# Two-turn orders on ScalarE and VectorE, extra work dealt out anew, and a fixed place for VectorE's loop

**Trace summary.** One profiled execution on the slowest core, in us unless ns is written; L12 is line 12 of the kernel. 1 busy time (PEld: TensorE's weight loads), 2 busy tenths in 40 slices (PEclk: granted clock), 3 DMA queues, 4 the chain that ended last, 5 costly groups with the idle time before them and its releaser, 6 DMA issues.

```text
span 1427.0 us, 38829 instructions
## 1 busy us (share of the span) xinstructions
PE 1279.1 (90%) x11323; PEld 1093.3 (77%) x11331; DVE 1032.3 (72%) x4813; ACT 945.3 (66%) x3265; POOL 591.6 (41%) x913
## 2 busy tenths in 40 slices
PE   5799977889989898989898989898989898989997
PEld 4688766777878787878787878787878787878885
DVE  6977689677767676767676767676767676767774
ACT  4744476577767676767676767676767676767773
POOL 5722167244434343434343434343434343444432
PEclk9999999999999999999999999999999999999998
DMA  7000000000000000000000000000000000000000
GB/s 197 0 1 0 1 1 1 1 2 2 1 9 0 8 0 8 0 8 0 8 0 8 0 8 0 8 0 8 0 8 0 8 0 8 0 8 0 8 1 16
DMA packets 14366, 12.33 MB, mean 9 GB/s; under 512 B 710, under 2 KB 12523, under 8 KB 14059
## 3 DMA queue, kind: packets, MB, share of 16 engines
q1 hardware_dynamic: 14240, 11.19, 3.0%
q10 hardware_dynamic: 10, 0.00, 0.0%
HBM read 7.00 MB, written 4.19 MB: 8 GB/s over the span
## 4 chain that ended last, share of the span: by engine, by line
PE 41%; issue 20%; DVE 20%; ACT 15%; DMA 1%; POOL 1%; DVEq 1%; SPq 1%; ACTq 0%; POOLq 0%
ACT pr L762 11%; PE ps L1090 7%; PE ps L1064 6%; DVE neg_max L519 4%; DVE pT L534 4%; PE ps L1035 4%; DVE qk_lo L505 4%; DVE ps L519 3%; ACT qk_hi L747 3%; PE ps L1050 3%; PE ps L1037 2%; PE ps L1036 2%; PE ps L922 2%; PE ps L1081 2%; PE ps L944 2%
## 5 line engine op out<-in xcount | busy, mean ns | idle before, releaser
L762 ACT ACTIVATE pr<-ps,neg_max 128x128 f32<-128x128 f32 (+1 forms) x1024 | 429.5, 438 | 166.9 <-DVE neg_max L519 166.9
L325 POOL TENSOR_TENSOR pr<-pr,rinv 128x256 f32<-128x256 f32 x256 | 157.8, 616 | 674.5 <-DVE rinv L527 674.5
L519 DVE CUSTOM_DVE_ANT_0 ps<-ps,mask 128x128 f32<-128x128 f32 (+1 forms) x1024 | 329.3, 389 | 21.3 <-issue 20.1
L505 DVE TENSOR_TENSOR qk_lo<-ps,qk_hi 128x512 fp32r<-128x512 f32 x256 | 177.0, 691 | 185.1 <-ACT qk_hi L747 185.0
L327 POOL TENSOR_TENSOR pr<-pr,rinv 128x512 f32<-128x512 f32 x256 | 266.7, 1042 | 0.0
L1035 PE MATMUL ps<-x_hi,wqk_hi 128*128 128x256 f32 x512 | 173.6, 339 | 86.1 <-DVE qk_lo L505 85.9
L762 ACT ACTIVATION_READ_ACCUMULATOR pr<-ps,neg_max 128x1 f32 x1024 | 225.6, 220 | 0.0
L1064 PE MATMUL ps<-ident,pr 128*128 128x128 f32 x1536 | 217.9, 280 | 2.0 <-POOL pr L327 0.9
L1064 PEld LDWEIGHTS ps<-ident,pr 128*128 128x128 f32 x1536 | 187.8, 145 | 20.1 <-issue 1.9
L534 DVE COPY pT<-ps 128x512 f32<-128x512 f32 x256 | 175.4, 685 | 36.5 <-PE ps L1064 35.0
L1035 PEld LDWEIGHTS ps<-x_hi,wqk_hi 128*128 128x128 f32 x512 | 99.0, 193 | 129.4 <-DVE qk_lo L505 107.3
(11 more groups left out here) (168 smaller groups left out, 2382.9 us busy)
## 6 DMA issues: line engine op xcount, KB each, us to landing
out<-x_all SPq DMA_DIRECT2D x16, 256.0 KB, 2.3
x_all<-L_attn_x SPq DMA_DIRECT2D x1, 768.0 KB, 6.3
x_all<-L_attn_x SPq DMA_DIRECT2D x1, 512.0 KB, 3.9
space<-L_attn_Q SPq DMA_DIRECT2D x1, 512.0 KB, 16.2
space<-L_attn_K SPq DMA_DIRECT2D x1, 512.0 KB, 10.2
space<-L_attn_V SPq DMA_DIRECT2D x1, 512.0 KB, 11.2
space<-L_attn_W SPq DMA_DIRECT2D x1, 512.0 KB, 12.4
dft_s<-dft SPq DMA_DIRECT2D x1, 192.0 KB, 2.8
```

The source lines that it names most:

```text
L505: nc.vector.tensor_tensor(qk_lo[:, j].rearrange("p s k -> p (s k)"), ps[:, BANK_QK, :], qk_hi[:, j].rearrange("p s k -> p (s k)").bitcast( ...
L519: last = nc.vector.tensor_tensor_reduce(o, o, mask[:, T - w:T], -1.0, -MASKED, ALU.add, ALU.min, neg_max[:, j, 2 * h + qt:2 * h + qt + 1])
L762: last = nc.scalar.activation(dst, ps[:, BANK_S + 2 * j + h, qt * P:qt * P + w], ACT.Exp, bias=neg_max[:, j, at:at + 1], scale=-1.0, accum ...
```

**Starting point.**

- median of 3 runs: 1427.1 us (1424.35 to 1427.32)
- profiled execution: time, span: 1428.73 us, 1427.0 us
- TensorE matmul (PE) busy: 1279.1 us, 90% of the span
- TensorE weight load (PEld) busy: 1093.3 us, 77%
- VectorE (DVE) busy: 1032.3 us, 72%
- ScalarE (ACT) busy: 945.3 us, 66%
- GpSimd (POOL) busy: 591.6 us, 41%
- chain of work that ended last: PE 41%, issue 20%, DVE 20%, ACT 15%

**Reference program.**

```python
def _L1_attn_ref(x, Q, K, V, W):          # x is the layernorm of the residual stream
    q = jnp.einsum('qdh,bcd->bhcq', Q, x) * sq      # 16 heads of 64
    k = jnp.einsum('qdh,bcd->bhcq', K, x) * sq
    v = jnp.einsum('vdh,bcd->bhcv', V, x) * sv
    att = jnp.einsum('bhcq,bhCq->bhcC', q, k) / d_query
    att = jnp.where(causal, att, -jnp.inf)
    p = jax.nn.softmax(att, axis=-1)
    y = jnp.einsum('bhcC,bhCv->bhcv', p, v)
    return jnp.einsum('dvh,bhcv->bcd', W, y) * (math.sqrt(d_embed / d_value) / num_heads)

x = x + _L1_attn_ref(_layernorm(x), ...)
x = x + 0.5 * _L1_ffn_ref(_layernorm(x), ...)       # fft, sparse weights, inverse fft: one 128x128 product
```

**Modification.** Six things are altered. (1) ScalarE's y_out, the eviction of the products with V, is moved from the end of an odd turn to the start of the next even turn, ahead of the eviction of Q and K. (2) ScalarE's first exponentials of an even turn come after that eviction and not before it. (3) On VectorE the inversion of the sums stands ahead of the low part of Q and K in every turn; the layernorm of z and the low part of x come after it. (4) The transposes of x move from turn 1 to turn 2 of a batch, the layernorm statistics from 2 to 4, the projection's start from 2 to 3, and the value products from turns 5, 6, 7 and 0 to turns 6, 7, 0 and 1. (5) Two of the first batch's value products move into its turns.

```diff
--- before.py
+++ after.py
@@ -87,12 +87,12 @@
         turn(before, t)
 
 
-def batches(eng, batch):
+def batches(eng, batch, loop):
 
 
     batch(0, 0, first=True)
     batch(1, 1)
-    with eng.Fori(1, B // 2 - 1) as i:
+    with loop(1, B // 2 - 1) as i:
         for j in range(2):
             batch(Count(i, 2, j), j)
     batch(B - 2, 0)
@@ -224,7 +224,7 @@
         BANK_OUT = 5
         V_BANKS, W_BANKS = (4, 7), (0, 6)
         BANK_QK, BANK_S, BANK_X, BANK_T, BANK_Y = 0, 1, 5, 6, 7
-        FIRST_V_BANKS = (BANK_X, BANK_T, BANK_Y, BANK_X)
+        FIRST_V_BANKS = (BANK_X, BANK_T)
 
 
 
@@ -239,7 +239,7 @@
 
 
 
-        X_TURN, LN_TURN, W_TURN, V_TURN, Z_TURN = 1, 2, 2, 5, 6
+        X_TURN, LN_TURN, W_TURN, V_TURN, Z_TURN = 2, 4, 3, 6, 6
 
         def pr_of(p):
 
@@ -350,7 +350,7 @@
                     if p == Z_TURN and not first:
                         z_inv_std(b - 1)
 
-            batches(pool, batch)
+            batches(pool, batch, pool.Fori)
             z_inv_std(B - 1)
 
 
@@ -595,22 +595,19 @@
             def batch(b, jb, first=False, last=False):
                 for p in range(PAIRS):
                     n, j = b * PAIRS + p, p % 2
-                    if p % 2 == 0:
-                        inv_sum(n, j)
+                    if p == LN_TURN + 3 and has_batch(b + 2):
+                        ln_soft_norm(b + 2, jb)
+                    inv_sum(n, j)
+                    if p == LN_TURN and has_batch(b + 2):
+                        ln_soft_stats(b + 2, jb)
+                    if p == Z_TURN and not first:
+                        z_stats(b - 1)
+                    if not (last and p >= PAIRS - 2):
+                        qk_low(n + 2, j)
                     if p == 0 and above_0(b - 1):
                         z_norm(b - 2)
-                    if p == X_TURN + 1 and not last:
+                    if p == X_TURN and not last:
                         x_low(b + 1, 1 - jb)
-                    if p == LN_TURN and has_batch(b + 2):
-                        ln_soft_stats(b + 2, jb)
-                    if p == LN_TURN + 3 and has_batch(b + 2):
-                        ln_soft_norm(b + 2, jb)
-                    if p == Z_TURN and not first:
-                        z_stats(b - 1)
-                    if p % 2 == 1:
-                        inv_sum(n, j)
-                    if not (last and p >= PAIRS - 2):
-                        qk_low(n + 2, j)
                     if p == W_TURN + 2 and not first:
                         add_z(b - 1)
                         if above_0(b - 1):
@@ -621,7 +618,7 @@
                         mask_scores(n + 1, 0)
                         mask_scores(n + 2, 1)
 
-            batches(dve, batch)
+            batches(dve, batch, lambda start, end: nc.Fori(start, end, engines=[dve.engine], head_slot={dve.engine: 0}))
             z_norm(B - 2)
             probs_T(B * PAIRS - 1, 1)
             add_spectral(B - 2, B)
@@ -809,37 +806,38 @@
             for c in range(2):
                 values_out(0, 0, c, FIRST_V_BANKS[c])
             qk_high(1, 1)
-            values_out(0, 0, 2, FIRST_V_BANKS[2])
             exp_head(0, 0, 0, 0)
             exp_head(0, 0, 1, 0)
-            values_out(0, 0, 3, FIRST_V_BANKS[3])
 
             def batch(b, jb, first=False, last=False):
                 for p in range(PAIRS):
                     n, j = b * PAIRS + p, p % 2
-                    if p % 2 == 0:
-                        exp_head(n + 1, 1, 0, pr_of(p + 1))
+                    if p % 2 == 0 and p > 0:
+                        y_out(b, jb, p - 1, first)
+                    if p == 0 and not first:
+                        y_out(b - 1, 1 - jb, PAIRS - 1)
                     if not (last and p >= PAIRS - 2):
                         qk_high(n + 2, j)
                     if p == X_TURN and above_0(b - 1):
                         z_xT_out(b - 2)
                     if p == X_TURN and not last:
                         x_high(b + 1, 1 - jb)
+                    if p % 2 == 0:
+                        exp_head(n + 1, 1, 0, pr_of(p + 1))
+                    if p < 2:
+                        values_out(b, jb, p + 2)
                     if p >= V_TURN and not last:
                         values_out(b + 1, 1 - jb, p - V_TURN)
-                    if p == 0 and not first:
-                        values_out(b, jb, 3)
                     if not (first and p == 0):
                         probs_T(n - 1, 1 - j)
                     if p % 2 == 0:
                         exp_head(n + 1, 1, 1, pr_of(p + 1))
-                    else:
-                        if not (last and p == PAIRS - 1):
-                            exp_head(n + 1, 0, 0, 0)
-                            exp_head(n + 1, 0, 1, 0)
-                        y_out(b, jb, p, first)
-
-            batches(act, batch)
+                    elif not (last and p == PAIRS - 1):
+                        exp_head(n + 1, 0, 0, 0)
+                        exp_head(n + 1, 0, 1, 0)
+
+            batches(act, batch, act.Fori)
+            y_out(B - 1, 1, PAIRS - 1)
             z_xT_out(B - 2)
             probs_T(B * PAIRS - 1, 1)
             last_y_out()
@@ -1124,10 +1122,7 @@
             pe.wait_ge(qklo_ready, 1)
             qk_product(1, 1, 0, 1)
             scores(0, 0, 0)
-            values(0, 0, 2, FIRST_V_BANKS[2])
             scores(1, 0, 1)
-            pe.wait_ge(v_ready, 1)
-            values(0, 0, 3)
 
             def batch(b, jb, first=False, last=False):
                 for p in range(PAIRS):
@@ -1136,9 +1131,9 @@
                         pe.wait_ge(qklo_ready, count(n + 2))
                         qk_product(n + 2, (p + 2) % PAIRS, jb if p + 2 < PAIRS else 1 - jb, j)
 
-                    if p == 0 and not first:
-                        pe.wait_ge(v_ready, count(4 * b + 3))
-                        values(b, jb, 3)
+                    if p < 2:
+                        pe.wait_ge(v_ready, count(4 * b + (p + 2)))
+                        values(b, jb, p + 2)
                     if p == X_TURN:
                         pe.wait_ge(v_ready, count(4 * (b + 1)))
                         if not last:
@@ -1178,7 +1173,7 @@
                             products(n - 2, PAIRS - 1, 1 - jb, 1, 0)
                         products(n - 1, p - 1, jb, 0, 1)
 
-            batches(pe, batch)
+            batches(pe, batch, pe.Fori)
             pe.wait_ge(out_ready, B - 2)
             spectral_transpose(B - 2)
             probs_transpose(B * PAIRS - 1, 1, pr_of(PAIRS - 1), B * PAIRS // 2)
```

**After the run.** The edit saved 7.1% of the run time.

The kernel with the whole change takes 1324.66 us (median of 4 runs, 1323.54 to 1325.51), against 1425.72 us before; the ratio is 0.9294, with a 95% interval of 0.9272 to 0.9316. The forecast was 1353 us, 1318 to 1400.

What follows compares the result with a forecast made beforehand. TensorE was taken to bound the attention stage, 1279.1 us busy of 1427.0. The sum was 1427 - 62 (slot and slow clock) - 12 (shorter even-turn waits) - 0 (dealing) = 1353 us, range 1318 to 1400.

Steps and rivals of the forecast that it cites:

- The stall of about 2.2 us once a pass: VectorE idle after its first reciprocal in each batch-loop pass, 14 times, 29.4 us in all; read as its instructions being fetched.
- a head start for the next fetch: At VectorE's batch-loop head: the fixed place gives a full block to run while the next is fetched; 2.75 of 3.46 us go.
- 62 us for the slot: Head of each batch-loop pass: 2.75 us of TensorE's wait and 1.65 us of slow clock go, 4.4 x 14.
- 12 us for the shorter waits in front of even turns: Even turns without projection work: QK evicted ahead of an exponential shrinks TensorE's 0.67 us waits, 36 us in all, by 12.
- 0 us for the dealing: Value products, transposes and projections dealt one turn later: claimed to add and remove no work, 0 us.
- The way to the slower side: Stall stays 2.2 us at the jump back, before the reciprocal; y_out delays qk_lo by 0.4 us: 1441 us; chance slower 0.08.

**Why the prediction was right, and where it was not.**

**What made the kernel faster.** Half of it is the place of VectorE's batch loop in its instruction blocks, and half is the order of work. Before, the loop was fetched again in every pass, five packets at a time, and VectorE and then TensorE stood still for it. With the loop's head at a fixed slot and nothing else changed, the kernel took 1371.6 us for 1426.7, 55.1 us less, and VectorE's instruction packets fell from 93 to 28. On top of that, ScalarE's new order took 32.4 us, VectorE's 2.0 (within the spread of the runs) and the new dealing 12.5. With everything but the fixed place the kernel took 1375.5 us, and 1324.7 us with it.

**The stall of about 2.2 us once a pass, read as an instruction fetch near the end of a block: right.** 8 KB of instructions move about 2 us before it ends. With the loop's head at slot 208, reckoned to be 48 instructions ahead of a boundary, this stall was gone. As many packets as before were fetched, and the one for the next block came just as soon after the jump, but VectorE had instructions left to run meanwhile. Without a fixed slot, and with all else as in the change, the stall stood there with 28.0 us in 13 passes. How many instructions the head then lies ahead of the boundary was not measured. That they are few is inferred from the stall standing right behind the pass's first reciprocal.

**That the gain is a head start for the next fetch, with no term for the jump back: incomplete.** There is a first stall, in front of the pass's first reciprocal, and it comes from the loop's length and place together. The listing of the loop has about 315 instructions. Counted from slot 208 they reach into a third block, and the loop is fetched again in every pass: 92 packets of instructions and 1337.6 us. From slot 0 or 128 they lie in two blocks, and no more than the 27 or 28 packets of the first time through are fetched: 1324.7 and 1324.3 us. So some 13 us of the slot's gain come from the loop staying loaded, and some 38 us from the second stall; both figures hang on one run at slot 208. The Trainium skill has a rule that fits, in "Runtime: NRT & Kernel Launch", under "Instruction fetch mechanics": a taken branch whose target is outside the two loaded pages, of 256 instructions each, has to fetch it before execution goes on. The packets agree, 92 with the loop over three blocks and 27 or 28 over two.

**62 us for the slot, with the slow clock in it: about right.** Measured were 55.1 us with the slot alone and 50.9 us when it was taken from the whole change. The sum took 4.4 us from each of 14 passes. The stall stands in 13 of them, after each jump back, and with the slot alone a pass gave 4.2 us: TensorE's gap of 3.46 us shrank to 0.88, and 1.65 us of slow clock went. That makes 55 us, so the term was too large by one pass and by 0.2 us in each of the others. The slow clock went as forecast: where TensorE stood still for 3.4 to 3.7 us its granted clock was 0.50 to 0.52 afterwards, the 1.2 GHz level, in 12 of the 13 passes after a jump back, and with the slot alone the mean clock rose from 0.973 to 0.993, with matmuls of 0.38 us for 0.55. The sum had no collision in it, and there is one: set free, the normalisation of z ran beside GpSimd's multiplication and took 1.61 us for 0.60. It reached TensorE with some 0.2 us a pass only.

**12 us for the shorter waits in front of even turns: too small by far.** The mechanism was right, that the eviction of Q and K ahead of an exponential lets VectorE and TensorE go on sooner, and the term was mis-sized. The forecast had counted 36 us of such waits (85.9 less 14 times 3.5 is 36.9; by the trace, which has 13 long waits and a short one, it is 39.4) and then cut them to a third. One reason was that y_out would now stand ahead of the eviction, the other that 20 us of the waits "sit in the same chain". ScalarE's order alone took 32.4 us, and TensorE's wait for qk_lo fell from 53.6 to 18.2 us. The first reason was a misreading of the change: y_out closed the odd turn and stood ahead of the eviction before too, where it took 0.60 us, and nothing but the exponential between the two has moved. It does not delay the eviction, since it runs while TensorE is still making Q and K. The second reason does not hold either, as 35.4 us of the wait went.

**0 us for the dealing: wrong.** It adds and removes no work, but it measured 12.5 us. With both engines' new orders and the old turns, the output projection had come to wait for y_out, 15.0 us in all, where it waited 1.4 us with ScalarE's order alone. The dealing starts the projection one turn later and takes this wait away, but TensorE's wait for qk_lo grows from 3.9 to 14.0 us, so the waits give 4.9 us. The other 7.5 us are TensorE's busy time, 1255.1 us before and 1247.6 after for the same instructions; why it fell stays open. A turn on which an extra piece of work is put is also a promise about when its inputs are ready.

**The sum.** The slot's term was 7 us too large and the other two were 35 us too small together, so the time came out 28 us below the forecast, inside its range. The two kinds of error offset each other in part, which is luck.

**The way to the slower side, a stall that stays at the jump back:** it exists, 20 us over 13 jumps when the loop lies over three blocks and 13 us of the kernel's time, and it stood in the kernel before as well, where 1.51 us in front of the reciprocal were put down to ScalarE. The change as made does not have it. Its other half, a delay by y_out, did not come, as y_out had not moved.

**What to carry to other kernels.**

When one engine is idle with no releaser at the same place of every pass of a loop, count the instruction packets of the run: if they grow with the passes, the loop doesn't stay loaded, and placing its head so that the body lies in as few blocks as it can is worth trying before any reordering; the exact slot didn't matter here as long as that held (0 and 128 gave the same time). When a wait has been taken out, read the waits again: here the next one, the projection's for y_out, showed up only once the wait for qk_lo was nearly gone. Before discounting a gain because something now stands ahead of it, look on the timeline of the kernel before at whether it stood there already and whether it fits into idle time. When a total of waits is divided by the passes, look at the first pass by itself: it has no jump back.

**What the runs showed of the hardware.**

- A stall in one engine can cost more than its length elsewhere. VectorE's stall of 2.24 us, with what stood behind it, left TensorE idle for 3.46 us, and its next 3.3 us ran at a granted clock of 0.51. Idle times of 0.88 us at the head of a pass were followed by none of this. In between it did not always happen: in the kernel with everything but the fixed slot, gaps of 2.7 to 3.3 us were followed by 0.50 to 0.58 ten times, by 0.73 once and by the full clock twice (gaps of 2.9 and 3.1 us).
- The same instruction fetch costs a stall or nothing, by what the engine has left to run. 8 KB moved at 611.5 to 612.0 us in the kernel without a fixed slot, with VectorE idle for 2.33 us, and at 598.1 to 598.6 us with the head at slot 208, with VectorE busy throughout.
- Two TENSOR_SCALAR instructions of 128x128 floats took 0.60 us by themselves and 1.61 us when GpSimd's TENSOR_TENSOR on SBUF ran beside them for 1.56 us. With 0.8 us of overlap, in the second batch of each pass, they took 0.89 us, before and with the slot alone. VectorE's busy time rose from 1032.3 to 1045.6 us with the slot alone and fell to 1025.3 us in the kernel after. There the normalisation runs after qk_lo, only the last 0.2 us of the multiplication overlap it, and its two instructions took 0.60 us.
- VectorE's instructions came in packets of 8 KB (0.75 MB in 93), those on q8 in 16 KB (0.38 MB in 23).
